# Four PSUM banks instead of two under the input projection of a Mamba + BitNet layer

## What was changed

The PSUM tensor of p2 grows from two banks of 512 columns to four. TensorE, and ScalarE in both halves, go round the four banks, and TensorE waits for the copy of the chunk four before the one that it is about to make, instead of two before. No instruction is added or removed, and the order on each engine is the same.

```diff
--- before.py
+++ after.py
@@ -675,7 +675,7 @@
                 cvac = psb("p2_cvac", [128, L], F32)
                 xld = [psb(f"p2_xld{i}", [128, L], BF16) for i in range(2)]
                 szb = [psb(f"p2_szb{i}", [128, LOWN], BF16) for i in range(2)]
-                ps_in = pps("p2_psin", [128, 2 * 512], F32)
+                ps_in = pps("p2_psin", [128, 4 * 512], F32)
                 RTD = FF // 128
                 cdb = [psb(f"p2_cd{i}", [128, DM], F32) for i in range(2)]
                 pb_d = psb("p2_pbd", [128, DM], BF16)
@@ -757,13 +757,13 @@
                         for m in range(2 * MT):
                             tensor.wait_ge(gp, m + 1)
                             for c in range(chunks_of(m)):
-                                if gchunk >= 2:
+                                if gchunk >= 4:
                                     tensor.wait_ge(ac,
-                                                   evac_done[gchunk - 2])
+                                                   evac_done[gchunk - 4])
                                 cw = CW_L if m < MT else CW_LO
                                 coloff = (c * CW_L if m < MT
                                           else LOWN + c * CW_LO)
-                                bank = gchunk % 2
+                                bank = gchunk % 4
                                 mi = None
                                 for k in range(KT):
                                     mi = tensor.matmul(
```

## What the kernel has to compute

```python
xn = _layernorm(x)
# Mamba branch (d_model 2048, d_inner 4096, conv width 4, state 16)
proj = xn @ in_proj_w.T                    # 2048 -> 2 x 4096
x_bld, z_bld = jnp.split(proj, 2, axis=-1)
xc = _silu(causal_depthwise_conv(x_bld, conv_w) + conv_b)
x_dbl = xc @ x_proj_w.T                    # dt_lo, B, C
delta = softplus(dt_lo @ dt_proj_w.T + dt_proj_b)
h = exp(delta * negA) * h + (delta * xc) * B      # scan over 2048 steps
y = (h . C + xc * D) * _silu(z_bld)
attn = y @ out_proj_w.T
# FFN branch (hidden 8192): absmax-quantized activations, ternary weights
ffn = h_bitlinear(silu(bitlinear(xn, w_gate)) * bitlinear(xn, w_up), w_down)
out = x + attn + ffn
```

## Where the time went without the edit

| what | value |
|---|---|
| time, median of 3 (lowest to highest) | 9308.8 us (9304.95 to 9338.58) |
| profiled execution: its time, its span | 9328.5 us, 9326.9 us |
| spans of the 8 cores | 9269.9 to 9326.9 us |
| DVE (VectorE) busy | 6711.7 us (72%) |
| PE (TensorE matmul) busy | 3176.8 us (34%) |
| ACT (ScalarE) busy | 2254.9 us (24%) |
| matmuls of L769: first and last start | 1789.7 and 2762.7 us |
| copies of the x half (L788): first and last start | 1796.5 and 2484.9 us |

### Its profile

One profiled execution on the slowest core, in us unless ns is written; L12 is line 12 of the kernel. 1 busy time (PEld: TensorE's weight loads), 2 busy tenths in 40 slices (PEclk: granted clock), 3 DMA queues, 4 the chain that ended last, 5 costly groups with the idle time before them and its releaser, 6 DMA issues. The chain is left out here.

```text
span 9326.9 us, 42719 instructions; the slowest of 8 cores (9269.9 to 9326.9 us)
## 1 busy us (share of the span) xinstructions
PE 3176.8 (34%) x11636; PEld 1218.8 (13%) x11636; DVE 6711.7 (72%) x3865; ACT 2254.9 (24%) x1762; POOL 710.9 (8%) x877
## 2 busy tenths in 40 slices
PE   0000000377785333333332333333332713334444
PEld 0000000133331111111111111111111301111111
DVE  0144634755640699999999999999997059999993
ACT  5322023212112333233333333333331000010000
POOL 0135640000111000000000000000000000000000
PEclk9999999988876666666666666666666857677777
DMA  9898984334582333333333333333333324555654
GB/s 306 296 327 309 321 289 153 104 144 149 189 305 107 137 137 134 128 137 135 131 137 134 113 134 137 134 132 136 136 130 120 108 100 144 171 200 208 208 195 172
DMA packets 403726, 1606.17 MB, mean 172 GB/s; under 512 B 45601, under 2 KB 94881, under 8 KB 356129
## 3 DMA queue, kind: packets, MB, share of 16 engines
q1 hardware_dynamic: 342434, 1376.89, 43.0%
q0 software_dynamic: 61056, 226.55, 6.4%
HBM read 1385.06 MB, written 218.10 MB: 172 GB/s over the span
## 5 line engine op out<-in xcount | busy, mean ns | idle before, releaser
L1281 DVE TENSOR_TENSOR_SCAN p_h<-p_da,p_u 128x4096 bf16<-128x4096 f32 x256 | 2225.1, 8692 | 19.2 <-issue 0.4
L1232 ACT ACTIVATE p_da<-p_e,nega 128x2048 f32<-128x2048 f32 x512 | 997.1, 1994 | 2642.6 <-DVEq L1305 2135.1
L1202 PE MATMUL p_psm<-p_tu,p_q1all 128*128 128x512 bf16 x2048 | 737.2, 539 | 1275.8 <-ACTq L1260 1275.8
L1202 PE MATMUL p_psm<-p_tg,p_q1all 128*128 128x512 bf16 x2048 | 557.3, 441 | 1407.4 <-DMA p_tg<-tern_g 1006.6
L769 PE MATMUL p_psin<-xnT,p_wb 128*128 128x512 bf16 x3072 | 774.4, 419 | 212.4 <-ACTq L794 180.0
L1503 PE MATMUL p_psd<-p_td,p_q3t 128*128 128x512 bf16 x2048 | 563.5, 408 | 317.9 <-DMA p_td<-tern_d 305.8
L1277 DVE TENSOR_TENSOR p_u<-p_p,p_brg 128x2048 bf16<-128x2048 bf16 x512 | 604.3, 1222 | 6.4 <-DMA p_crg<-crep_sp 1.9
L310 ACT ACTIVATE pw_junk<-pw_w 128x2048 bf16<-128x2048 f32 x192 | 366.6, 1909 | 920.1 <-DVEq L378 349.6
L1303 DVE TENSOR_TENSOR p_yac<-p_yac,p_tmp 128x2048 f32<-128x2048 f32 x224 | 513.5, 2293 | 17.1 <-issue 0.4
L1202 PEld LDWEIGHTS p_psm<-p_tu,p_q1all 128*128 128x128 bf16 x2048 | 255.5, 129 | 1757.5 <-issue 1705.2
L1202 PEld LDWEIGHTS p_psm<-p_tg,p_q1all 128*128 128x128 bf16 x2048 | 222.0, 110 | 1743.1 <-issue 1583.7
(11 more groups left out here) (151 smaller groups left out, 4950.8 us busy)
## 6 DMA issues: line engine op xcount, KB each, us to landing
p_brg<-brep_sp SPq DMA_DIRECT2D x256, 1024.0 KB, 4.8
p_td<-tern_d SPq DMA_DIRECT2D x512, 512.0 KB, 5.4
p_crg<-crep_sp SPq DMA_DIRECT2D x256, 512.0 KB, 5.8
pw_w<-w_gT SPq DMA_DIRECT2D x16, 4096.0 KB, 26.7
pw_c<-w_gT SPq DMA_DIRECT2D x16, 4096.0 KB, 23.9
pw_w<-w_uT SPq DMA_DIRECT2D x16, 4096.0 KB, 36.6
pw_c<-w_uT SPq DMA_DIRECT2D x16, 4096.0 KB, 19.3
pw_w<-w_dT SPq DMA_DIRECT2D x64, 1024.0 KB, 6.4
```

The source lines that it names most:

```text
L1202: mi = tensor.matmul(ps_m[midx % 4][:, :], q1all[:, (lt2 * KT + k) * 128: (lt2 * KT + k + 1) * 128], src[:, k * CW_FF: (k + 1) * CW_FF], s ...
L1232: scalar.activation(dab[p % 2][:, h * L:(h + 1) * L], ebuf[:, :], AF.Exp, scale=nega[:, t * DS + n: t * DS + n + 1])
L1281: vector.tensor_tensor_scan(hb[:, :], dab[p % 2][:, :], ub[:, :], 0.0, OP.mult, OP.add)
```

## On the chip

Run time went down by 2.3%.

| | before | after |
|---|---|---|
| median (lowest to highest), 8 runs each | 9306.9 us (9296.6 to 9338.6) | 9099.8 us (9066.5 to 9127.7) |
| ratio, 95% interval | | 0.977 (0.975 to 0.979) |
| profiled execution: span of the slowest core | 9326.9 us (core 0) | 9097.0 us (core 6) |
| x half (first to last copy of L788), cores 0, 1, 4 to 7 | 687.4 to 688.5 us | 458.1 us (0, 1, 4, 5); 490.2 and 489.2 us (6, 7) |
| x half, cores 2 and 3 | 704.5 and 704.6 us | 458.1 and 458.2 us |

The gain is all in the x half, and it is larger there than the sum had it. Core 6 shows it most plainly: its span fell from 9293.6 to 9097.0 us, 196.6 us, and its x half by 197.3 us, from 687.5 us. Core 4, span 9269.9 to 9049.3 us, gained 220.6 us, and its x half 229.3 us.

What follows compares the result with a forecast made beforehand. The prediction took TensorE as the x half's limit, the period falling from 21.7 to about 16.5 us; of at most 31 x 5.8 = 180 us it counted 160, so 9309 - 160 = about 9150 us, range 9110 to 9215 us.

Steps and rivals of the forecast that it cites:

- the sum: X half: at most 31 x 5.8 = 180 us of waits go, 160 us counted, giving 9309 - 160 = about 9150 us.
- the z half gives nothing: Z half: no such wait, TensorE 93% busy and DMA 93%, so no gain was counted there.
- later blocks only start earlier: Blocks after the projection: they begin earlier, and the scan with its busy VectorE takes what it took.
- the loop of waits: X half: matmuls, last copy, convolution, Silu and first copy; with four banks about 30 us for two tiles, 15 us each.
- the rate of the matmuls: X half: TensorE still needs 16.1 to 16.9 us per tile once its 5.8 us wait is gone.
- TensorE 16.1 to 16.9: X half: TensorE's time left per tile in us, the longest, so the limit, with a period of about 16.5 us.
- loop 15: X half: matmuls, last copy, convolution, Silu and first copy, spanning two tiles with four banks, 15 us per tile.
- VectorE 14: X half: VectorE's time left per tile without its wait for the last copy, about 21.7 - 7.7 = 14 us.
- the clock of the load: X half: granted clock 0.86 at 74% busy, as at 93% busy in the z half, so expected to hold.
- the prediction's doubt: X half: denser matmuls drop the granted clock to 0.6, 23 us per tile, about 9350 us; chance of slower 0.01.

## Review

### Why the prediction was wrong

**The main cause of the 207 us: two costs of one wait.** With two banks TensorE stood 5.8 us per tile of the x half until ScalarE had copied the chunk two back, which it did only behind the Silu that waits for VectorE's convolution. With four banks a whole tile fits, this wait is 0.5 us, and the x half fell from 688 to 458 us on four of the six cores that had about 688 us, and from 705 to 458 us on the two others. About 66 us of the 230 us are the clock: with the two banks kept and the stops filled with matmuls that nobody reads, the granted clock went from 0.86 to 1.00 and the x half from 688 to 622 us. The 688 us are from another chip than the 622 us; on one chip that kernel was 0.5 to 1.0% faster than before, 50 to 95 us. The other 164 us are the stops themselves, 19.7 us per tile with filled stops against 14.4 us with four banks.

**What was right.** The wait, the order of ScalarE's work that causes it, and that it ends with four banks; that the z half gives nothing (262.3 to 266.5 us before, 262.4 to 266.8 us after), since its DMA is full (its length hardly followed the clock before: 262.3 us on core 4 at a granted clock of 0.98, 266.5 us on core 0 at 0.86); that later blocks only start earlier. That the stops' own part came to 164 us, beside the 160 us of the sum, is partly luck: the sum had the period fall from 21.7 us to TensorE's 16.5 us, and what the stops gave was a fall from 19.7 us, at full clock, to VectorE's 14.4 us. A third bank alone, which leaves a stop of 2.3 us per tile, gave 9186 us where the kernel before took 9341 us on the same chip, so part of the gain, as the loop of waits has it.

**The step that failed: the rate of the matmuls.** The prediction took TensorE's 16.1 to 16.9 us per tile, measured while it stopped once per tile, as what a TensorE without stops would need, found it the longest of three terms (TensorE 16.1 to 16.9, loop 15, VectorE 14) and set the period at 16.5 us. But the 16.1 us held a cost of the stops. After a stop of 5.8 us the matmuls ran 0.43 us apart (1.2 GHz), and the first chunk was ready after 6.65 us; with the stops filled it was ready after 3.71 us. The mean clock of 0.86 was not the clock of the load but the mean of 0.50 (1.2 GHz) behind a stop and 1.00 (2.4 GHz) later. The prediction took it for the clock of the load because the z half, 93% busy, had 0.86 too; but there it was 0.98 at first and 0.81 later, another cause with the same mean. Without stops the 64 matmuls take 13.97 us, and with them the loop is shorter as well. Then VectorE's 14.4 us, which the prediction had as 14 us, is the longest term, as the run with its comparisons made twice shows: 2.6 us more work per tile made the period 2.6 us longer, on all cores. The missed part is 31 x (16.5 - 14.4) = 65 us, and 9150 - 65 = 9085 us. The measured 9099.8 us is 15 us above that; what follows can account for it.

**What the slowest core adds.** In the profiled execution two of the eight cores, 6 and 7, ran stretches at a granted clock of 0.81, in which TensorE was busy without a gap and took 16.7 us per tile, so their x half took 490 us; as the slowest core sets the time, that execution had 9097 us, while the other cores had 9036 to 9079 us. In the three fastest of the eight timed executions (9066 to 9074 us) no core's granted clock, over the whole kernel, was under 0.765; in the five others (9099 to 9128 us) at least one pair of cores had 0.753 to 0.762, not the same pair each time. That denser matmuls cost clock was the prediction's doubt, at a fall to 0.6 in the x half; the x half had 1.00 on six cores and a mean of 0.90 on two. Nor is it shown that the denser matmuls bring the 0.81: before the change cores 2 and 3 had it in the x half with the stops in place, and with the stops filled, on another chip and with TensorE 95% busy, no core had it there. The Trainium skill, "TensorE: Matmul & The Clock Gate", section "What's actually happening", has a third level of 13/16, 0.81, under dense matmuls on three cores of a die, for the whole die. The level is that of the trace. Its reach is not: from 1960 to 2080 us cores 6 and 7 had 0.81, and cores 4 and 5 of the same die 1.00, doing the same work. What picks the cores stays open.

### What to carry to other kernels

A busy time read beside stops is not the engine's rate without them: look at the first matmuls behind the stop, and use those far from it for the sum. When a wait on the path goes, take each engine's own work per period again at the rate it will then have; here the limit passed from the wait to VectorE, 14.4 us, with TensorE at 14.0 us hard behind it. And where ScalarE's copies stand behind another engine's long operation, a ring of PSUM banks that holds a whole tile lets TensorE run through. A mean clock that is the same in two blocks need not have the same cause: read it in short stretches.

### What the runs showed of the hardware

- The same load ran at a mean granted clock of 0.86 with stops of 5.8 us in a period of 21.9 us and of 1.00 with stops of 0.4 to 1.0 us. With stops of 2.3 us it fell behind some of them only (64 matmuls in 13.97 or 15.52 us).
- 22 matmuls whose result nobody reads, put into each stop, made the kernel faster by 0.8%.
- 0.81 can be granted to two cores of a die while its others, doing the same, have 1.00; it also showed on cores 2 and 3 before the change, and on another chip's cores 2 and 3 with three banks, where the x half took 538 and 541 us as on the cores with 0.96.
